# A decoder kernel whose first expert stage gathers its second half inside the self attention, with unused dense products in the expert tiles

## The chip, the cores and the metric

The kernel runs on one core of one Trainium2 chip. Its time is the device time of one execution in microseconds. Engines are named TensorE (PE in the profile), VectorE (DVE), ScalarE (ACT), GpSimd (POOL) and SyncE (SP).

## What is computed

Two decoder layers over 32 sequences of 128 rows with 128 features, x[32, 128, 128]. Each layer adds to x a self attention, a cross attention and a feed-forward part, each of the layer-normed x. The change touches the feed-forward part of layer 0, a mixture of 8 experts with the two best per row, and the self attention of layer 1:

```python
logits = jnp.einsum('btd,de->bte', x, Wg) + bg
top2_vals, top2_idx = jax.lax.top_k(logits, 2)
scores = jax.nn.softmax(top2_vals, axis=-1)
h = jnp.einsum('btd,edh->bteh', x, W1) + b1[None, None]
h = jax.nn.gelu(h, approximate=False)
y = jnp.einsum('bteh,ehd->bted', h, W2) + b2[None, None]
out = jnp.einsum('bted,bte->btd', y, combine)      # combine: scores at the two chosen experts
return _layer_norm(x + out, gamma, beta)
```

The self attention of layer 1 has 16 heads of 64 with one shared key and value head, a causal mask, and a layer norm before and behind it.

## The kernel before

The residual x lies in SBUF (`xres`) for the whole kernel. Five functions run one after the other: `layer0_attention`, `layer0_experts`, `layer1_self_attention`, `layer1_cross_attention`, `layer1_experts`. Between two of them all engines meet in barriers and the semaphores are cleared (`phase`).

**`layer0_experts`** (profile names e_...) norms all rows into `xn`, chooses two experts per row, and works out for each (row, expert) pair an address in a sorted table, so that 128 rows of one expert lie together. This is done in two halves of 16 sequences. GpSimd scatters the rows into `slots_in` in DRAM (L870). Then 80 tiles of 128 rows, 40 for each half, are streamed, eight in a turn, ten turns. `stream_turn` writes out a turn: before tiles 0 and 4 `turn_tiles` (L1180) turns four loaded tiles of 128x128 f32 into a PSUM bank; `up` (L1190, L1191) multiplies a tile with the expert's first matrix as 16 products, two tiles ahead; ScalarE does GELU and a cast (L1101, L1104), VectorE the low part (L1037); `down` (L1202, L1203) has 13 products. On TensorE a turn begins with loading ten expert offsets from SBUF into registers. Ahead of the first tile stand four unused 128x512 f32 products (`WARM`, L1220). SyncE loads the tiles and saves the results to `slots_out` (L825, L829).

Once the first half's results are saved, GpSimd gathers for four sequences at a time the two result rows of each row (`yg`, L883), and VectorE adds them, weighted with `gate`, to `xn` into `acc` (`combine`, L1051). Four of the eight such groups are added in turns 6 to 9 of the stream, the other four behind the last tile, since their results are then only complete.

**`layer1_self_attention`** (s_...) takes four sequences a turn as slots, eight turns. The order of each engine's work is made by `timetable` from estimated lengths and is the same in each turn; `run` writes out turn 0's part, loops over turns 1 to 7 and writes out the late rest. Stages that belong to the turn before are called with i - 1. Each slot has four norms (`norm` on VectorE, `power` on GpSimd L1329, then `centre` L1376 or `gain_and_add` L1384, L1388); the first of them reads `acc` and finishes the expert part. VectorE further does `queries_low`, `keys_low`, four `row_max` (L1406) and four `total`; GpSimd four `scale` (L1342, 128x512) and two `shift` (L1337). GpSimd's order around the change, with the group in brackets, is in each slot: scale(2), shift(1), power(2), scale(3), scale(0), power(3), scale(1), shift(0), power(0), power(1). On VectorE row_max(2) and row_max(3) are followed by gain_and_add(0), then keys_low.

`Steps` counts VectorE's instructions on a semaphore, so that an instruction can wait for an earlier one of its own engine; in a loop the awaited value is computed in a register (L92).

Of the kernel before, what the change touches and what calls it, by code (L numbers as in the profile page):

```python
# [78 lines left out]
class Steps:  # L79
# [14 lines left out]
    def enter(self, turn, per_turn):  # L94
        self.base, self.n, self.turn, self.per_turn = self.n, 0, turn, per_turn

    def leave(self, turns):
        assert self.n == self.per_turn, self.n
        self.base, self.n, self.turn, self.per_turn = self.base + turns * self.per_turn, 0, 0, 0
# [50 lines left out]

def run(eng, order, turns, stages, steps=None, per_turn=0):


    def call(name, s, i, group):
        stages[name](s, i) if group is None else stages[name](s, i, group)

    for name, s, late, group in order:
        if not late:
            call(name, s, 0, group)
    with eng.Fori(1, turns) as i:  # L160
        if steps:
            steps.enter(i - 1, per_turn)
        for name, s, late, group in order:
            call(name, s, i - 1 if late else i, group)
    if steps:
        steps.leave(turns - 1)
    for name, s, late, group in order:
        if late:
            call(name, s, turns - 1, group)
# [533 lines left out]

def layer0_experts(nc, a, xres, acc, xs, ys):

# [12 lines left out]
    HID4 = CH * P  # L718
    WARM = 4
    STRIDE = 4 * HID4  # L720
    BIG = 3.0e38
    with phase(nc) as ctx:
        def sb(name, shape, dt=F32):
            return ctx.enter_context(nc.sbuf_tensor(f"e0_{name}", shape, dt))

        def sem(name):
# [7 lines left out]
        stat, mom, rstd = sb("stat", [P, NSEQ, 6]), sb("mom", [P, NSEQ, 2]), sb("rstd", [P, NSEQ])  # L734
        xn, xt = sb("xn", [P, NSEQ, P]), sb("xt", [P, 2, TG * P])
        logit, rest, top = sb("logit", [P, NSEQ, E]), sb("rest", [P, SB, E]), sb("top", [P, NSEQ, 8])
# [8 lines left out]
                                             sb("slot_lo", [P, SB, KEPT], I32), sb("slot_tile", [P, SB, KEPT], I32))  # L745
        address = sb("address", [P, NSEQ, KEPT], I32)
        above, share = sb("above", [P, NSEQ, E]), sb("share", [P, NSEQ, E])
        gap, ratio, scale = sb("gap", [P, NSEQ]), sb("ratio", [P, NSEQ]), sb("scale", [P, NSEQ])
        same, gate = sb("same", [P, NSEQ, KEPT, E]), sb("gate", [P, NSEQ, KEPT])
        staged, wts = sb("staged", [P, WR, HID4]), sb("wts", [P, E, 2, 2, HID4], F16)  # L750
# [51 lines left out]
        def _(sp):  # L802
# [38 lines left out]
            for r in range(RING):  # L841
                save(HALVES * TURNS - 1, r)

        @block.gpsimd
        def _(pool):
# [28 lines left out]

            for b in range(QUADS):
                h = b // (QUADS // HALVES)
                if b % (QUADS // HALVES) == 0:
                    for r in range(RING):
                        pool.wait_ge(y_out[r], 16 * ((h + 1) * TURNS + 1))
                pool.wait_ge(combined, b + 1)  # L880
                for q in range(QUAD):
                    for k in range(KEPT):
                        pool.indirect_dma_start(yg[:, b % CR, q, k, :], None, ys[0:(h + 1) * TILES * P, :],  # L883
                                                bass.IndirectOffsetOnAxis(ap=address[:, b * QUAD + q, k:k + 1], axis=0)
                                                ).then_inc(gathered[b % CR], 16)

        @block.vector
        def _(dve):
# [157 lines left out]
            def combine(b):  # L1046
                dve.wait_ge(gathered[b % CR], 16 * QUAD * KEPT * (b // CR + 1))
                for k in range(KEPT):
                    for q in range(QUAD):
                        n = b * QUAD + q  # L1050
                        m = dve.scalar_tensor_tensor(acc[:, n, :], yg[:, b % CR, q, k, :], gate[:, n, k:k + 1],  # L1051
                                                     xn[:, n, :] if k == 0 else acc[:, n, :], ALU.mult, ALU.add)
                    if k < KEPT - 1:
                        steps.mark(m)
                        steps.after()
                m.then_inc(combined, 1)

            stream(dve, TURNS, x_low, hidden_low, results)
            for i in range(TURNS, 2 * TURNS):
                stream_turn(i, i == 2 * TURNS - 1, x_low, hidden_low, results)  # L1060
                if i > TURNS:
                    combine(i - TURNS - 1)
            for b in range(TURNS - 1, QUADS):
                combine(b)

# [47 lines left out]
        def _(pe):  # L1113
# [62 lines left out]
            def turn_tiles(i, r):  # L1176
                pe.wait_ge(rows_in[r], i * 16 + 16)
                pe.wait_ge(xl_ready, i * RING + (r + 1))
                for j in range(TG):
                    m = pe.transpose(turned[r][:, j * P:(j + 1) * P], xg[:, r, j, :], ident[:, :])  # L1180
                m.then_inc(rows_ps, 1)
# [37 lines left out]
            for _ in range(WARM):  # L1219
                pe.matmul(bank[6][:, :], ident[:, :], xn[:, 0:TG, :].rearrange("p j d -> p (j d)"), start=True, stop=True)  # L1220
            turn_tiles(0, 0)
# [7 lines left out]

def layer1_self_attention(nc, a, xres, acc):  # L1230

# [5 lines left out]
    D = 64  # L1237
    NORMS = 4
    with phase(nc) as ctx:
        def sb(name, shape, dt=F32):  # L1240
            return ctx.enter_context(nc.sbuf_tensor(f"s1_{name}", shape, dt))

        def sem(name):
# [16 lines left out]
        pt, total, rcp = sb("pt", [P, SL, H * P]), sb("total", [P, SL, H]), sb("rcp", [P, SL, H])  # L1260
        aot = sb("aot", [P, SL, HC, P])
        bank = [[ctx.enter_context(nc.psum_tensor(f"s1_bank{s}{b}", [P, 512], F32)) for b in range(2)]
                for s in range(SL)]
# [5 lines left out]
                   ("shifted", "aot_ps"))  # L1269
        NLOADS = 12  # L1270

        def normed(n, before, use, length):
# [48 lines left out]
        def _(pool):  # L1321
# [22 lines left out]

            run(pool, order["pool"], TURNS, {"power": power, "shift": shift, "scale": scale})

        @block.vector
        def _(dve):
# [6 lines left out]
            dve.tensor_scalar(wq[:, :], wq[:, :], 1.0 / D, None, ALU.mult).then_inc(consts, 1)  # L1355
            steps = Steps(dve, vsteps)

            def normed_rows(s, i, n):
# [51 lines left out]
            def total_and_reciprocal(s, i, g):  # L1410
# [9 lines left out]
                "norm": norm, "centre": centre, "gain_and_add": gain_and_add, "queries_low": queries_low,  # L1420
                "keys_low": keys_low, "row_max": row_max, "total": total_and_reciprocal}, steps, SL * 14)

# [1035 lines left out]
def decoder(nc, a, scratch, out):  # L2458
    xs = nc.dram_tensor("slots_in", (256 * P, P), F32, kind="Internal").ap()
    ys = nc.dram_tensor("slots_out", (256 * P, P), F32, kind="Internal").ap()  # L2460
    with nc.sbuf_tensor("xres", [P, NSEQ, P], F32) as xres:
        layer0_attention(nc, a, xres, scratch, xs)
        with nc.sbuf_tensor("acc", [P, NSEQ, P], F32) as acc:
            layer0_experts(nc, a, xres, acc, xs, ys)
            layer1_self_attention(nc, a, xres, acc)
        layer1_cross_attention(nc, a, xres)
        layer1_experts(nc, a, xres, xs, ys, out)
# [81 lines left out]
```

## Time and profile before

| | us |
|---|---|
| median of 3 runs | 2428.75 |
| lowest, highest | 2415.67, 2451.76 |
| the profiled execution | 2424.02 |
| its span, first to last instruction | 2422.2 |

All rows below come from the one profiled execution, so sums made from them are to be set against 2424.02. Mean granted clock of TensorE over it: 0.774 of full speed. Times in rows count from the span's start.

### The profile page before, as it was taken

How to read it: one execution, taken by the hardware profiler on the slowest of the kernel's cores; microseconds unless marked ns; L12 is line 12 of the kernel's file. 1: busy time of each engine (PE TensorE's matmuls, PEld its weight loads, DVE VectorE, ACT ScalarE, POOL GpSimd, SP SyncE). 2: the span in 40 equal slices, each digit the busy share in tenths (PEclk: the TensorE clock that was granted, in tenths of full speed). 3: DMA queues.
4: the chain of work that ended last, by engine and by line, in shares of the span. 5: the costliest groups of instructions: out<-in, count | busy, mean ns of one | idle time of the engine just before them, and what ended most of it. 6: DMA issues, size and time to landing. Idle time of an engine off the chain costs nothing. (4 is left out here: it accounts for less than half of the span.)

```text
span 2422.2 us, 50392 instructions
## 1 busy us (share of the span) xinstructions
PE 1733.8 (72%) x14854; PEld 1227.0 (51%) x14855; DVE 1577.0 (65%) x5503; ACT 1286.8 (53%) x3522; POOL 843.7 (35%) x964
## 2 busy tenths in 40 slices
PE   4888999659999905888888747777777754188730
PEld 3666666546666604555555534445445433166520
DVE  1777777452222315888888769898888877366742
ACT  1888888213333403666666647777777742344310
POOL 1000000264012153455545422332223225773646
PEclk8999999555586957999999956766666665599965
DMA  5011110031011120000000000000000001565531
GB/s 134 34 47 40 40 75 39 22 105 56 27 44 50 46 60 5 2 0 0 0 0 0 0 14 6 4 5 4 4 5 4 2 21 59 188 216 186 185 100 56
DMA packets 101260, 114.05 MB, mean 47 GB/s; under 512 B 25938, under 2 KB 70298, under 8 KB 99106
## 3 DMA queue, kind: packets, MB, share of 16 engines
q1 hardware_dynamic: 79650, 70.92, 9.5%
q0 software_dynamic: 12288, 25.19, 3.3%
q10 hardware_dynamic: 9216, 16.78, 1.9%
q8 instruction: 35, 0.57, 0.1%
q14 instruction: 71, 0.58, 0.1%
HBM read 59.32 MB, written 53.49 MB: 47 GB/s over the span
## 5 line engine op out<-in xcount | busy, mean ns | idle before, releaser
L1666 POOL TENSOR_TENSOR c_sc<-c_over,c_ex 128x512 f32<-128x512 bf16 x128 | 149.0, 1164 | 368.6 <-DVE c_over L1743 368.6
L1807 ACT ACTIVATE c_ex<-c_sc,c_nmx 128x128 f32<-128x128 f32 x512 | 163.6, 390 | 83.2 <-POOL c_sc L1666 78.1
L1448 ACT ACTIVATE s_ex<-s_bank,s_nmx 128x128 f32<-128x128 f32 x512 | 149.4, 396 | 97.7 <-DVE s_nmx L1406 97.7
L1037 DVE TENSOR_TENSOR e_hl<-e_hidden,e_hh 128x512 f16<-128x512 f32 x80 | 55.4, 692 | 206.0 <-ACT e_hh L1104 204.3
L519 ACT ACTIVATE eh<-eh,nmx 128x128 f32<-128x128 f32 x512 | 163.9, 397 | 24.9 <-DVE nmx L446 24.8
L1894 PE MATMUL c_bank<-c_ident,c_sc 128*128 128x128 f32 x512 | 118.9, 376 | 68.5 <-POOL c_sc L1666 67.8
L1342 POOL TENSOR_TENSOR s_ex<-s_ex,s_rcp 128x512 f32<-128x512 f32 x128 | 135.4, 1058 | 83.7 <-DVE s_rcp L1417 83.2
L372 POOL TENSOR_TENSOR rstd<-mom,neghalf 128x1 f32<-128x1 f32 x64 | 35.3, 551 | 363.0 <-DVE mom L423 363.0
L2075 POOL DMA_INDIRECT e_yg<-slots_out,e_address x128 | 123.6, 966 | 104.0 <-DMA slots_out<-e_yo 53.0
L883 POOL DMA_INDIRECT e_yg<-slots_out,e_address x64 | 63.2, 988 | 249.6 <-issue 152.4
L2065 POOL DMA_INDIRECT slots_in<-e_xn,e_address x128 | 127.4, 995 | 53.0 <-issue 38.7
L1728 DVE MATCH_REPLACE8 c_rest<-c_top,c_sc 128x128 f32<-128x128 f32 x512 | 135.4, 276 | 2.1 <-issue 2.1
L1101 ACT ACTIVATE e_hidden<-e_bank 128x512 f32<-128x512 f32 x80 | 47.8, 598 | 166.9 <-PE e_bank L1191 166.9
L1720 DVE MAX8 c_top<-c_sc 128x8 f32<-128x128 f32 x512 | 111.1, 279 | 27.1 <-ACT c_sc L1797 26.0
L1894 PEld LDWEIGHTS c_bank<-c_ident,c_sc 128*128 128x128 f32 x512 | 79.8, 191 | 96.4 <-issue 92.3
L1329 POOL TENSOR_TENSOR s_rstd<-s_mom,s_neghalf 128x1 f32<-128x1 f32 x128 | 70.4, 550 | 156.0 <-DVE s_mom L179 155.8
L1736 DVE MAX8 c_next<-c_rest 128x8 f32<-128x128 f32 x512 | 110.6, 278 | 4.9 <-DVE c_rest L1728 4.9
L1190 PE MATMUL e_bank<-e_xh,e_wts 128*128 128x128 f16 x640 | 111.1, 266 | 1.5 <-DVE e_xl L1032 1.5
L1454 ACT COPY s_pt<-s_bank 128x512 f32<-128x512 f32 x128 | 80.0, 626 | 41.8 <-PE s_bank L1520 41.8
L441 DVE TENSOR_TENSOR eh<-bank,btab 128x512 f32<-128x512 f32 x128 | 87.6, 684 | 22.2 <-PE bank L628 22.2
L2415 PE MATMUL e_bank<-e_xh,e_wts 128*128 128x128 f16 x512 | 73.8, 237 | 33.7 <-DVE e_xl L2232 13.7
L1480 PE MATMUL s_bank<-s_xt,s_wq 128*128 128x128 f32 x512 | 73.0, 301 | 33.1 <-ACT s_xt L1430 33.1
(418 smaller groups left out, 5541.9 us busy)
## 6 DMA issues: line engine op xcount, KB each, us to landing
e_xg<-slots_in SPq DMA_DIRECT2D x84, 256.0 KB, 2.7
slots_in<-zeros SPq DMA_DIRECT2D x16, 1024.0 KB
slots_out<-e_yo ACTq DMA_DIRECT2D x64, 256.0 KB
slots_out<-e_yo SPq DMA_DIRECT2D x20, 256.0 KB
e_staged<-in_L_ffn_W SPq DMA_DIRECT2D x16, 256.0 KB, 3.8
e_staged<-in_L_ffn_keys SPq DMA_DIRECT2D x16, 256.0 KB, 3.5
e_staged<-in_L_ffn_values SPq DMA_DIRECT2D x16, 256.0 KB, 3.5
slots_in<-e_xn,e_address POOLq DMA_INDIRECT x192, 2.2
```

Source lines behind the costliest of these rows:

```text
L519: m = act.activation(eh[:, s, h * P:(h + 1) * P], eh[:, s, h * P:(h + 1) * P], ACT.Exp, bias=nmx[:, s, h:h + 1])
L1190: pe.matmul(out, weight(v, 0, w, c), x[:, r, cols], start=n == 0, stop=False)
L1342: pool.tensor_tensor(e, e, rcp[:, s, g * HG:(g + 1) * HG].unsqueeze(2).to_broadcast([P, HG, P]), ALU.mult).then_inc(t.p.sem[s], 1)
L1448: m = act.activation(ex[:, s, h * P:(h + 1) * P], bank[s][g % 2][:, h % HG * P:(h % HG + 1) * P], ACT.Exp, bias=nmx[:, s, h:h + 1])
L1666: pool.tensor_tensor(sc[:, s, g * 512:(g + 1) * 512].rearrange("p (h k) -> p h k", h=HG), over[:, s, :, :], ex[:, s, :].rearrange("p (h k) ...
L1720: m = dve.max(top[:, s, h, :], sc[:, s, h * P:(h + 1) * P])
L1728: m = dve.match_replace(rest[:, s, h % HG, :], top[:, s, h, :], sc[:, s, h * P:(h + 1) * P], -3.0e38)
L1736: m = dve.max(next_[:, s, h, :], rest[:, s, h % HG, :])
L1807: m = act.activation(ex[:, s, h % HG * P:(h % HG + 1) * P], sc[:, s, h * P:(h + 1) * P], ACT.Exp, bias=nmx[:, s, h:h + 1])
L1894: m = pe.transpose(bank[s][g % 2][:, j * P:(j + 1) * P], sc[:, s, h * P:(h + 1) * P], ident[:, :])
L2065: pool.indirect_dma_start(xs, bass.IndirectOffsetOnAxis(ap=address[:, q, k:k + 1], axis=0), xn[:, q, :], None).then_inc(scattered[b // HBA ...
L2075: pool.indirect_dma_start(yg[:, b % CR, q, k, :], None, ys[0:(b // (HSEQ // QUAD) + 1) * TILES * P, :], bass.IndirectOffsetOnAxis(ap=addre ...
```

## The change

- `layer0_experts` no longer gathers or adds the second half (groups 4 to 7). It normalises straight into the buffer that was `acc`, adds the first half in place, and hands `address` and `gate` on. SyncE waits at its end for the last saves.
- `layer1_self_attention` gathers sequence 16 + (i-1)*4 + s in turn i (1 to 4), slot s, one indirect DMA behind scale of group 1 and one behind group 3, and adds it in turn i + 1 behind row_max of group 3, two operations with a wait for each. The first norm of that sequence is in turn i + 3.
- For this, turns 1 to 5 of VectorE and GpSimd are written out; their loops cover turns 6 and 7. The other engines' loops stay.
- `turn_tiles` issues two 128x512 f32 products ahead of its four transposes, which write the same bank and overwrite them. The four of `WARM` read `staged` in place of `xn`.

```diff
@@ run
-def run(eng, order, turns, stages, steps=None, per_turn=0):
+def run(eng, order, turns, stages, steps=None, per_turn=0, written=0, beside=None):
...
-    with eng.Fori(1, turns) as i:
+    if steps:
+        steps.enter(0, per_turn)
+    for i in range(1, 1 + written):
         if steps:
-            steps.enter(i - 1, per_turn)
+            steps.again(i - 1)
+        for name, s, late, group in order:
+            call(name, s, i - 1 if late else i, group)
+            beside(name, s, i, group)
+    with eng.Fori(1 + written, turns) as i:
+        if steps:
+            steps.again(i - 1)
@@ layer0_experts, sync
             for r in range(RING):
                 save(HALVES * TURNS - 1, r)
+            for r in range(RING):
+                sp.wait_ge(y_out[r], 16 * (HALVES * TURNS + 1))
@@ layer0_experts, gpsimd
-            for b in range(QUADS):
-                h = b // (QUADS // HALVES)
-                if b % (QUADS // HALVES) == 0:
-                    for r in range(RING):
-                        pool.wait_ge(y_out[r], 16 * ((h + 1) * TURNS + 1))
+            for r in range(RING):
+                pool.wait_ge(y_out[r], 16 * (TURNS + 1))
+            for b in range(QUADS // HALVES):
@@ layer0_experts, vector
-                        m = dve.scalar_tensor_tensor(acc[:, n, :], yg[:, b % CR, q, k, :], gate[:, n, k:k + 1],
-                                                     xn[:, n, :] if k == 0 else acc[:, n, :], ALU.mult, ALU.add)
+                        m = dve.scalar_tensor_tensor(xn[:, n, :], yg[:, b % CR, q, k, :], gate[:, n, k:k + 1],
+                                                     xn[:, n, :], ALU.mult, ALU.add)
...
-            for b in range(TURNS - 1, QUADS):
-                combine(b)
@@ layer0_experts, tensor, turn_tiles
                 pe.wait_ge(xl_ready, i * RING + (r + 1))
+                for _ in range(DENSE):
+                    pe.matmul(turned[r][:, :], ident[:, :], staged[:, 0, :],
+                              start=True, stop=True)
@@ layer1_self_attention, gpsimd
+            def gather(name, s, i, g):
+                if name == "scale" and g % 2 and i <= GATHERS:
+                    n, k = (i - 1) * SL + s, g // 2
+                    if i > HELD:
+                        pool.wait_ge(combined[s], KEPT * (i - HELD))
+                    pool.indirect_dma_start(yg[:, i % HELD, s, k, :], None, ys[:, :], bass.IndirectOffsetOnAxis(
+                        ap=address[:, FIRST + n, k:k + 1], axis=0)).then_inc(gathered[s], 16)
+
+            run(pool, order["pool"], TURNS, {"power": power, "shift": shift, "scale": scale}, written=GATHERS + 1,
+                beside=gather)
@@ layer1_self_attention, vector
+            def combine(name, s, i, g):
+                if name == "row_max" and g == NG - 1 and i > 1:
+                    n = (i - 2) * SL + s
+                    x = acc[:, FIRST + n, :]
+                    dve.wait_ge(gathered[s], 16 * KEPT * (i - 1))
+                    for k in range(KEPT):
+                        dve.scalar_tensor_tensor(x, yg[:, (i - 1) % HELD, s, k, :], gate[:, FIRST + n, k:k + 1], x,
+                                                 ALU.mult, ALU.add).then_inc(combined[s], 1)
+                        dve.wait_ge(combined[s], KEPT * (i - 2) + k + 1)
```

Constants: `DENSE` = 2, `GATHERS` = 4, `HELD` = 2, `KEPT` = 2, `FIRST` = 16. `DENSE` stands in `layer0_experts` alone.

## Rows read from the trace of the kernel before

**Rows 1.** The page, part 1: each engine's busy us (share of the span) xinstructions.

```profile
PE 1733.8 (72%) x14854; PEld 1227.0 (51%) x14855; DVE 1577.0 (65%) x5503; ACT 1286.8 (53%) x3522; POOL 843.7 (35%) x964
```

**Rows 2.** Windows, expert stage: length, busy PE, PEld, DVE, ACT, POOL, PEclk, DMA share, GB/s.

```profile
548.70:848.90 300.20, 294.78 (x2364) 193.50 (x2364) 85.25 (x142) 106.27 (x176) 56.51 (x56) 0.68 0.14 44
```

**Rows 3.** Timeline, TensorE, expert stage: start us, us, line, operation, [idle before <-releaser].

```profile
654.97 1.11 PE L1180 MATMUL e_bank<-e_ident,e_xg 128*128 128x128 f32 x4
...
672.68 1.11 PE L1180 MATMUL e_bank<-e_ident,e_xg 128*128 128x128 f32 x4
...
685.67 0.66 PE L1180 MATMUL e_bank<-e_ident,e_xg 128*128 128x128 f32 x4 [1.02 <-issue]
...
697.42 0.66 PE L1180 MATMUL e_bank<-e_ident,e_xg 128*128 128x128 f32 x4
...
710.65 0.65 PE L1180 MATMUL e_bank<-e_ident,e_xg 128*128 128x128 f32 x4 [1.50 <-issue]
```

**Rows 4.** Waits, expert stage: engine line <- releaser: us in total, times, longest us.

```profile
PE e_bank L1180 <- issue: 6.3, 6, 1.5
```

**Rows 5.** Windows of 4 us, TensorE alone, expert stage and the products ahead of it.

```profile
540.00:544.00 4.00, 2.71 (x8) 0.82 0.49 176
...
672.00:676.00 4.00, 4.00 (x32) 0.68 0.23 74
...
712.00:716.00 4.00, 4.00 (x30) 0.52 0.40 117
```

**Rows 6.** Timeline, end of the expert stage and start of the self attention.

```profile
848.88 0.69 DVE L1044 COPY e_yo<-e_bank 128x512 f32<-128x512 f32 x1 [1.54 <-PE e_bank L1203]
...
850.65 1.14 DVE L1051 SCALAR_TENSOR_TENSOR acc<-e_yg,e_gate,acc 128x128 f32<-128x128 f32 x4
...
852.40 0.95 POOL L883 DMA_INDIRECT e_yg<-slots_out,e_address  x1 [33.71 <-DVE acc L1051]
...
891.52 0.95 POOL L883 DMA_INDIRECT e_yg<-slots_out,e_address  x1 [0.30 <-issue]
...
895.15 1.14 DVE L1051 SCALAR_TENSOR_TENSOR acc<-e_yg,e_gate,acc 128x128 f32<-128x128 f32 x4
...
901.78 0.35 SPq L1316 DMA_DIRECT2D s_wq<-in_s_wq  x1
```

**Rows 7.** Windows, two slots of the self attention; columns as in rows 2.

```profile
1060.80:1074.50 13.70, 11.48 (x114) 8.09 (x114) 12.04 (x34) 9.13 (x28) 7.26 (x10) 1.00 0.00 0
1088.30:1104.20 15.90, 13.11 (x114) 9.35 (x114) 12.86 (x34) 9.12 (x28) 7.24 (x10) 0.89 0.00 0
```

**Rows 8.** Timeline of VectorE, self attention; last, line L1376: ns min/median/max, starts.

```profile
920.04 0.34 DVE L1376 TENSOR_SCALAR s_xn<-xres,s_mom,s_rstd 128x128 f32<-128x128 f32 x1 [0.79 <-POOL s_rstd L1329]
...
1071.74 0.34 DVE L1384 SCALAR_TENSOR_TENSOR s_y<-acc,s_mom,s_rows 128x128 f32<-128x128 f32 x1
1072.20 0.35 DVE L1388 SCALAR_TENSOR_TENSOR xres<-s_y,s_rstd,xres 128x128 f32 x1
...
1088.34 1.16 DVE L1376 TENSOR_SCALAR s_xn<-xres,s_mom,s_rstd 128x128 f32 x1
...
L1376 DVE TENSOR_SCALAR s_xn<-s_xn,s_mom,s_rstd x32: 347/706/709, 922.1 to 1360.5; 128x128 f32<-128x128 f32 x32
```

**Rows 9.** The tile e_yg in the last stage: ns min/median/max, first and last start.

```profile
L2075 POOL DMA_INDIRECT e_yg<-slots_out,e_address x128: 941/947/1415, 2215.6 to 2411.3; - x128
L2253 DVE SCALAR_TENSOR_TENSOR xres<-e_yg,e_gate,xres x128: 337/346/421, 2253.3 to 2418.1; 128x128 f32<-128x128 f32 x128
```

**Rows 10.** Timeline of GpSimd, self attention.

```profile
1079.37 1.04 POOL L1342 TENSOR_TENSOR s_ex<-s_ex,s_rcp 128x512 f32<-128x512 f32 x1 [1.65 <-DVE s_rcp L1417]
...
1084.42 0.55 POOL L1329 TENSOR_TENSOR s_rstd<-s_mom,s_neghalf 128x1 f32<-128x1 f32 x1 [1.68 <-DVE s_mom L179]
...
1088.38 1.04 POOL L1342 TENSOR_TENSOR s_ex<-s_ex,s_rcp 128x512 f32<-128x512 f32 x1 [0.25 <-DVE s_rcp L1417]
```

**Rows 11.** Timeline of TensorE, the products ahead of the expert stage.

```profile
535.79 6.49 PE L1220 MATMUL e_bank<-e_xn,e_ident 128*128 128x512 f32 x8 [0.48 <-DVE e_whose L987]
```

## What I expect of the change

> **What bounds the kernel now.** I read the page first, for the engines' shares, then the windows of the first expert stage, TensorE's timeline there, the timeline of the stage's end, and last the self attention. No engine bounds the whole span: TensorE is busy for 72% and VectorE for 65% [rows 1]. The two stages that the change touches have different limits.
>
> In the streamed part of the first expert stage (548.7 to 848.9, 300.2 us) TensorE is busy for 294.78 us while VectorE has 85 and ScalarE 106; its mean granted clock is 0.68, a mix of the two levels, 1.2 GHz (0.50) and 2.4 GHz (1.00) [rows 2]. So (1.00 - 0.68) x 2 x 300.2 = 192 us of it ran at 1.2 GHz. What that costs is read from the starts of the transposes, one group for four tiles: 654.97 to 672.68 is 17.7 us at the low level, 685.67 to 697.42 is 11.7 us at the high one [rows 3], a ratio of 1.51. At the high level there is a pause at the start of a turn, 1.02 and 1.50 us [rows 3], six of them in all with 6.3 us [rows 4]; at the low level none shows. The clock rose in the 4 us that begin at 672, right behind a group of transposes, and had fallen in those that begin at 712, right behind the pause of 1.50 us [rows 3, 5].
>
> The stage's end is a tail in which TensorE does nothing and GpSimd gathers: the last result is copied at 848.88, the second half's 32 gathers are issued from 852.40 to 891.52, one each 1.25 us, VectorE adds the last four sequences by 896.29, and the next stage's first load is issued at 901.78 [rows 6].
>
> In the self attention VectorE sets the pace. A slot (one sequence) takes 13.70 us, with 12.04 us of VectorE; the rest is mostly its waits for its own results. GpSimd has 7.26 us, TensorE 11.48 us at 1.00 [rows 7]. In each turn of four slots one is longer, here 15.90 us, with the clock at 0.89 [rows 7].
>
> **Part 1, the tail goes.** The second half's gathers and 32 of the 64 additions leave the stage. What now ends it is the last save: GpSimd's first gather of the second half at 852.40 marks its landing. The additions that stay (two groups of four, the second at 850.65) end at 851.79 [rows 6], just before it. From the last VectorE work to the next stage's first load lay 901.78 - 896.29 = 5.5 us of barriers, which stay. New first load: 852.4 + 5.5 = 857.9, so the part is worth 901.78 - 857.9 = 43.9 us. The SyncE waits that are added wait for that same landing. The setup loads and copies of the self attention move as a whole. Bounds: 42 to 45.
>
> **Part 2, the additions come back in the self attention.** VectorE gets 32 scalar_tensor_tensor, two a slot in 16 slots, each followed by a wait for itself. One takes 0.34 us, and from the start of one to the start of the next that depends on it is 0.46 us (1071.74 to 1072.20) [rows 8]; I take 0.48. VectorE is in order and has no hole at that place, so a slot grows by 2 x 0.48 = 0.96 us: 16 x 0.96 = 15.4 us. Queued behind are the next slot's gain_and_add and the present one's keys_low, for which TensorE's scores wait; all of it shifts together. Bounds: 32 x 0.34 = 11 if all self-waits lie in holes, 32 x 0.71 = 23 if each meets a scale of GpSimd as the centring of s_xn does (0.706 us) [rows 8].
>
> The waits for `gathered` find rows issued a turn earlier, and those for `combined` on GpSimd an addition of the turn before; I cost both at nothing. If they were late, a turn's slots would each show a wait.
>
> **Part 3, the gathers on GpSimd.** Each costs 0.95 us (up to 1.42) [rows 9], and starts lie 1.25 apart [rows 6]. They stand behind scale of groups 1 and 3. Behind group 3 GpSimd was idle for 1.65 us before 1079.37, and behind group 1 comes one shift and then 1.68 us idle before the power at 1084.42 [rows 10]. 1.25 us fits both with 0.40 to spare, so I cost it at nothing. Without that cover it would be 32 x 1.25 = 40 us. The work that is hidden so lies on GpSimd's queue alone; the DMA engines are idle in this stage.
>
> Would such a gather stretch VectorE's work, or be stretched by it? In the last stage 128 gathers run amid VectorE additions of the same shape: these take 346 ns in the median and 421 at most, and the gathers 947 and 1415 [rows 9]. So hardly. The Trainium skill ("SBUF — State Buffer", "SBUF: two separate sides") speaks against the change: a DMA issued by GpSimd cannot write its descriptors while VectorE holds the shared port pair, and it quotes 3100 ns in place of 620. By that figure, an estimate, 32 gathers would each be late by some 2 us and the sum would lose up to 64 us. No row of a gather here shows it. That GpSimd and VectorE block each other does show: the centring operation with the source s_xn takes 706 ns in the median where its least is 347 [rows 8].
>
> **Part 4, turns written out.** In the looped turns the slot 0 centring takes 1.16 us in place of 0.35, its least: at 1088.34 it meets GpSimd's scale of 1.04 us at 1088.38 [rows 8, 10]. This is the one place a turn where VectorE had to compute a wait's value in a register right ahead of it. Behind it comes the long slot of 15.90 us. In written turns the values are constants. In turn 0, which is written out already, it takes 0.34 at 920.04 [rows 8]. Over five turns that returns between nothing and 5 x 2.2 (15.90 - 13.70) = 11 us; since the added work moves the two engines against each other anyway, I take 4.
>
> **Part 5, the dense products.** 20 groups of transposes (one in the lead, two in each of nine turns, one in the last) get two 128x512 f32 products each. Their like are the four ahead of the stage: 6.49 us from 535.79 [rows 11]. With 0.82 as the clock from 540 to 544 [rows 5] the level changed near 541.4, so 5.6 us went at 1.2 GHz and 0.85 at 2.4 GHz: 5.6 + 2 x 0.85 = 7.3 for four, 1.8 us each with the last one's modelled end, 1.7 without. Two cost 3.4 us at the low level and 1.7 at the high one. TensorE has no hole for them, so all of it is on the path: 20 x 1.7 = 34 us at the high level.
>
> What they can return is the low clock. Wholly at 2.4 GHz the stage would be 300.2 - 192 x (1 - 1/1.51) = 300.2 - 65 = 235 us, plus four more pauses of about 1.05 that the low level hid, 239. With the products 239 + 34 = 273. The four products ahead of the stage raised the clock after 5.6 us from rest, and four transposes of 1.11 us sufficed after a steady stream [rows 3, 5, 11], so two products in that stream should raise it each time. Falls will stay: the pause comes ahead of the turn's first products, and it precedes the fall at 712. I take four falls, each healed within 4 us, for the products run right behind: 4 us at the low level lose 2 us, 8 together. 273 + 8 = 281, against 300.2: 19 us. Bounds: 27 (no fall) and 9 (the fall lasts until the second group, four tiles at 17.7 in place of 11.7, in three more turns).
>
> **Sum**, against the profiled execution's 2424.0: 2424.0 - 43.9 + 15.4 - 4 - 19 = 2372.5. I add 2 for a gather or a clock that now and then misses its hole: 2375. The median of the runs shown is 2428.75, 4.7 above the profiled execution, and they reach from 2415.67 to 2451.76, as a share of low clock that varies from run to run would make them; 2375 is 2.2% under the median. A change of 2% (to 2380) is about what a measurement of this kernel tells from none.
>
> **Rivals.**
> - *The clock does not answer.* The products cost 64% x 3.4 + 36% x 1.7 = 2.8 us a group, 56 us, and raise nothing: 2424 + 56 - 43.9 + 15.4 - 4 = 2448, slower than before. It decides where the stage's clock stays under about 0.80. The rises behind much shorter groups [rows 3, 5] speak against it. Chance 0.05.
> - *TensorE's clock falls in the self attention.* VectorE's extra 0.96 us a slot leaves TensorE idle that much longer, and the long slot shows what a fall costs: 2.2 us. In all 16 slots 35 us: 2410; in some of them, 2385 to 2400. For it: the clock falls in long slots already. Against: the added hole lies elsewhere in the slot than the one that precedes that fall. Chance 0.13.
> - *Gathers miss their holes.* At twice their time, 1.9 + 0.3 between two = 2.2 us, each is late by 2.2 - 1.65 = 0.55, 18 us: 2393. The last stage's gathers speak against it [rows 9]. Chance 0.10. (This is the mechanism of the Trainium skill's page above.)
> - *All of it goes well.* No falls in the expert stage (8 less), part 4 whole (7 less), self-waits in holes (4 less): 2375 - 19 = 2356. Chance 0.22.
>
> The forecast case, 2366 to 2384, has 0.50. The range of 2355 to 2400 leaves out the first rival (0.05), the second's far end (0.06) and what of the fourth lies below 2355 (0.08). Faster by over 2% (under 2380): the fourth's 0.22 and 0.34 of the forecast's 0.50, 0.56. Within 2%: 0.42. Slower by over 2% (above 2477) needs the low clock throughout: 0.02.
>
> **What would show it.** Right: first load of the self attention about 9 us behind the last result; no second-half gather before it; expert stage near 281 us with a clock above 0.9; slots of 14.7 us in turns 2 to 5 and 13.7 behind; gathers under 1.4 us. Wrong: a granted clock under 0.9 in the expert stage, slots of 16 us with a clock under 0.95, a scale or power that starts late behind a gather, VectorE waiting for `yg`.

## The result

The changed kernel takes 2353.9 us (median of 4 runs, 2347.76 to 2355.31) against 2431.82 us before (4 runs, 2415.67 to 2451.76). The ratio is 0.9671, interval 0.9596 to 0.9746: 3.3% faster. 2375 was predicted, with a range of 2355 to 2400; the median lies 1 us below its low end. The direction was right, the gain was 78 us where 54 was forecast.

The profiled executions stand at 2424.0 and 2355.1 us.

**The expert stage's stream** is 33 us shorter. One window for each kernel, from the first transposes to the last product (length, busy PE, PEld, DVE, ACT, POOL, then the clock); first before, then after:

```profile
542.10:848.90 306.80, 298.97 (x2401) 195.97 (x2399) 86.64 (x144) 110.22 (x181) 61.59 (x61) 0.68 0.14 45
```

```profile
541.50:815.10 273.60, 262.82 (x2477) 170.12 (x2475) 87.13 (x144) 110.22 (x181) 56.89 (x59) 0.98 0.16 50
```

The clock went from 0.68 to 0.98. TensorE's timeline after, at the high level, across one whole turn (L1188 the dense products, four instructions for two of them; L1191 the transposes):

```profile
686.04 1.98 PE L1188 MATMUL e_bank<-e_staged,e_ident 128*128 128x512 f32 x4 [1.02 <-issue]
...
687.86 0.60 PE L1191 MATMUL e_bank<-e_ident,e_xg 128*128 128x128 f32 x4
...
698.90 1.98 PE L1188 MATMUL e_bank<-e_staged,e_ident 128*128 128x512 f32 x4
...
712.88 1.98 PE L1188 MATMUL e_bank<-e_staged,e_ident 128*128 128x512 f32 x4 [1.06 <-issue]
```

From one group to the next it is 12.86 us in the middle of a turn and 13.98 where the pause lies (1.06 us); before it was 11.75 in the middle of a turn at the high level, 12.99 and 13.23 where pauses of 1.02 and 1.50 us lay, and 17.7 at the low level [rows 3]. From the start of the products to the transposes is 1.82 us.

**The tail** is gone. Timeline at the stage's end, after; it answers to [rows 6]:

```profile
815.06 0.69 DVE L1054 COPY e_yo<-e_bank 128x512 f32<-128x512 f32 x1 [1.58 <-PE e_bank L1214]
...
815.66 2.30 DVE L1061 SCALAR_TENSOR_TENSOR acc<-e_yg,gate,acc 128x128 f32<-128x128 f32 x8
...
815.77 0.34 SPq L839 DMA_DIRECT2D slots_out<-e_yo  x1
...
819.39 0.35 SPq L1332 DMA_DIRECT2D s_wq<-in_s_wq  x1
```

From the last copy to the next stage's first load are 4.3 us where there were 52.9: 48.6 us, not 43.9.

**The self attention** grew by 3 us in all (489.9 from its first load to its last work before, 492.8 after). Windows of one slot with additions and of the five turns 1 to 5, after; then the same five turns before. They answer to [rows 7]:

```profile
948.30:962.70 14.40, 11.50 (x114) 8.16 (x115) 12.89 (x37) 9.16 (x27) 9.30 (x12) 1.00 0.03 9
...
892.40:1178.90 286.50, 230.55 (x2243) 163.46 (x2262) 254.43 (x693) 183.15 (x541) 177.84 (x232) 0.99 0.03 8
```

```profile
974.30:1258.60 284.30, 234.61 (x2261) 165.81 (x2262) 246.81 (x661) 183.07 (x541) 145.05 (x200) 0.98 0.00 0
```

The slot is 14.4 us long where 14.7 was expected, and VectorE has 12.89 us in it. The turns as a whole took 2.2 us more. The clock, 0.98 before, is 0.99.

### The profile page after: what moved, and what is told of

It reads as the page before. It is cut to its first block and busy times, and to the rows that moved or that the text cites. A ratio compares the mean times of both kernels' runs of the same rounds, so it can differ in the third digit from the quotient of the medians.

```text
span 2353.4 us, 50038 instructions
## 1 busy us (share of the span) xinstructions
PE 1686.0 (72%) x14899; PEld 1193.5 (51%) x14935; DVE 1575.7 (67%) x5503; ACT 1286.7 (55%) x3522; POOL 842.0 (36%) x964
## 5 line engine op out<-in xcount | busy, mean ns | idle before, releaser
L2111 POOL DMA_INDIRECT e_yg<-slots_out,e_address x128 | 123.1, 962 | 106.2 <-DMA slots_out<-e_yo 54.3
L2451 PE MATMUL e_bank<-e_xh,e_wts 128*128 128x128 f16 x512 | 73.6, 237 | 34.5 <-DVE e_xl L2268 13.5
L1448 DVE TENSOR_REDUCE s_total<-s_ex 128x4 f32<-128x512 f32 x128 | 87.2, 681 | 10.8 <-ACT s_ex L1484 10.5
L893 POOL DMA_INDIRECT e_yg<-slots_out,address x32 | 31.1, 971 | 175.4 <-issue 123.3
```

The costliest lines, as they stand in the source:

```text
L2451: m = pe.matmul(bank[2 + r % 2][:, cols], weight(e[j], w), x[:, r % XR, cols], start=n == 0, stop=n == 2)
```

## The experiments

Times are medians against the kernel before in the same set of runs; stage lengths are read from the traces.

### The two halves of the change alone

The first adds to the kernel before only this; the second takes it out of the changed kernel.

```diff
             def turn_tiles(i, r):
                 pe.wait_ge(rows_in[r], i * 16 + 16)
                 pe.wait_ge(xl_ready, i * RING + (r + 1))
+                for _ in range(DENSE):
+                    pe.matmul(turned[r][:, :], ident[:, :], staged[:, 0, :],
+                              start=True, stop=True)
```

> The kernel before with the two dense products in each group of transposes and nothing else. As the prediction had it (1.7 us a group on the path, four falls): 19 us faster. As the changed kernel's trace now suggests (a group spacing of 12.9 in place of 11.7 us, so 1.2 us a group, three falls of 3.4 us): about 33 us faster, streamed stage 267 us in place of 300, granted clock there 0.97. If the clock does not answer: 32 us slower.

Measured: 2388.0 against 2427.8 us, 40 us faster, ratio 0.9828 (0.9759 to 0.9897). The windows of its streamed part:

```profile
538.70:812.50 273.80, 262.84 (x2477) 170.26 (x2475) 87.28 (x144) 110.17 (x181) 57.61 (x59) 0.98 0.16 50
```

The stage lasted 411.3 us in place of 443.2, 31.9 less. So the second reading holds, with the same 0.98 of clock as in the changed kernel. The medians' 40 us contain the spread of the runs before, 2412 to 2440.

```diff
-    WARM, DENSE = 4, 2
+    WARM, DENSE = 4, 0
```

> The changed kernel without its dense products: the second half's gathers and additions moved, the turns written out. As the prediction had it (43.9 of the tail, less 15.4 for the additions, plus 4 for the written turns): 32 us faster. As the changed trace suggests (48.6 of the tail, less 3 in the self attention): 40 to 46 us faster. Streamed stage with the clock of the kernel before, 0.6 to 0.7. A third reading: the 6 us that the cross attention took longer in the changed kernel come from the move, then they show here too and 38 remain.

Measured: 2391.8 against 2427.8 us, 36 us faster, ratio 0.9828 (0.9754 to 0.9902). Between the first and the second reading; the runs reach from 2379 to 2400. In the profiled one, the slowest of them, the clock was lower yet than before:

```profile
538.60:863.50 324.90, 317.13 (x2401) 206.77 (x2399) 87.91 (x147) 110.16 (x181) 60.43 (x60) 0.61 0.14 43
```

The two halves' ratios multiply to 0.966, the whole has 0.967: within the intervals the gains add, and nothing shows that the halves touch one another. On the third reading the traces are divided. The cross attention took 588.7 us before and 594.7 after, and 595.6 in this trace, as that reading asks. But it took 595.5 in a kernel below in which nothing was moved, and 587.8 and 588.3 in two kernels that have the move. So the 6 us come without the move too and stay away with it; as seven of the nine traces with the move have 592.6 or more and one of the three without, whether the move makes them likelier is open.

### How many products, and where

```diff
-    WARM, DENSE = 4, 2
+    WARM, DENSE = 4, 1
```

> The changed kernel with one dense product in a group in place of two. If each product simply costs its time at the high clock and one raises the clock as well as two: 20 x 0.6 = 12 us faster than the changed kernel. If the second is needed to raise the clock at once after a fall or to keep it from falling: more low stretches, a clock of 0.85 to 0.93 in the streamed stage, and 0 to 15 us slower than the changed kernel.

Measured: 2339.6 us (2334.0 to 2348.5), ratio 0.9623 (0.9554 to 0.9692) to before; the changed kernel's runs in their own set were 2347.8 to 2355.3. That is 14 us less by the medians, but of two sets whose ratios' intervals overlap; what the traces show is the 8 us of the stream below. Windows of the streamed part, and starts of the groups (two instructions are one product):

```profile
543.30:808.80 265.50, 254.31 (x2439) 167.62 (x2437) 87.15 (x144) 110.19 (x181) 58.48 (x60) 0.94 0.16 52
...
699.48 1.12 PE L1188 MATMUL e_bank<-e_staged,e_ident 128*128 128x512 f32 x2
...
712.62 1.12 PE L1188 MATMUL e_bank<-e_staged,e_ident 128*128 128x512 f32 x2 [1.07 <-issue]
...
724.62 1.12 PE L1188 MATMUL e_bank<-e_staged,e_ident 128*128 128x512 f32 x2
```

Spacings of 13.1 and 12.0 us, and a stream of 265.5 us against 273.6. The clock is 0.94: 34 us were spent low, 24 of them from 548 to 572, until the rise behind the third group; with two products the clock rose behind the second. The saving outweighs it. So the first reading had the direction, and the second had a clock near this one; neither had the price of a product.

Three products:

```diff
-    WARM, DENSE = 4, 2
+    WARM, DENSE = 4, 3
```

> The changed kernel with three dense products a group. The spacing of groups in the middle of a turn was 11.7 us with none, 12.0 with one and 12.9 with two, at the high clock. If the first product only fills time in which TensorE had waited for its instructions, and each further one costs its full 0.85 us: 13.7 us, stage 20 x 0.85 = 17 us longer than with two. If the cost grows in proportion to the number (0.6 each): 13.5. If more products prevent the falls altogether, up to 5 us of it come back.

Measured: 2364.7 us in its one run. Windows and starts:

```profile
541.20:831.00 289.80, 279.25 (x2515) 177.44 (x2513) 87.39 (x144) 110.16 (x181) 57.31 (x59) 0.98 0.15 47
...
608.55 2.84 PE L1188 MATMUL e_bank<-e_staged,e_ident 128*128 128x512 f32 x6 [1.06 <-issue]
...
622.26 2.84 PE L1188 MATMUL e_bank<-e_staged,e_ident 128*128 128x512 f32 x6
```

13.71 us in the middle of a turn, and a stream of 289.8 us, 16.2 more than with two. The spacings with none, one, two and three products are 11.75, 12.00, 12.86 and 13.71: the first costs 0.25 us, each further one the full 0.85. The first reading holds. What the first fills is seen in TensorE's timeline at the high level, in the starts of the second product (`down`) of three tiles in a row, first before, then in the changed kernel:

```profile
699.63 0.28 PE L1202 MATMUL e_bank<-e_wts,e_hh 128*128 x2
...
702.37 0.28 PE L1202 MATMUL e_bank<-e_wts,e_hh 128*128 x2
...
705.25 0.28 PE L1202 MATMUL e_bank<-e_wts,e_hh 128*128 x2
```

```profile
690.01 0.28 PE L1213 MATMUL e_bank<-e_wts,e_hh 128*128 x2
...
692.66 0.28 PE L1213 MATMUL e_bank<-e_wts,e_hh 128*128 x2
...
695.31 0.28 PE L1213 MATMUL e_bank<-e_wts,e_hh 128*128 x2
```

Before, it is 2.74 and 2.88 us from tile to tile; behind dense products 2.65 and 2.65. Over the whole stream the 26 such steps that before has at the high level lie between 2.65 and 2.91 us, with a median of 2.77, and all 59 of the changed kernel are 2.65. So TensorE falls behind what it can do, by a tenth or two a tile. That a product which keeps it streaming for 0.85 us lets its instructions get ahead is argued from these rows, and fits the four spacings. The lead outlasts a group: in the kernel of the next experiment groups without products, each behind a group with two, keep a median of 2.65 too. Three products did not prevent the falls (clock 0.98 as with two).

Two products, but only at the start of a turn:

```diff
-                for _ in range(DENSE):
+                for _ in range(DENSE if r == 1 else 0):
```

> The changed kernel with the two products only in the group at the start of a turn, none in the middle (10 groups and the lead fall to 10). If the groups right behind the pause do all the work: the clock stays near 0.97 and 10 x 1.2 = 12 us are saved. If a fall shortly behind them then lasts the whole turn: each costs 12 us, and with three falls the time is 10 to 25 us above the changed kernel's.

Measured: 2345.0 us (2342.5 to 2354.5), ratio 0.9660 (0.9588 to 0.9732). Windows: the stream, then 4 us stretches around the start of one turn, and at the next (TensorE's columns are the first ones):

```profile
538.10:812.70 274.60, 258.73 (x2441) 168.12 (x2439) 86.61 (x144) 110.22 (x181) 57.98 (x60) 0.94 0.16 50
...
601.00:605.00 4.00, 3.86 (x8) 1.82 (x9) 0.27 (x1) 0.00 (x0) 0.00 (x0) 0.57 0.42 131
...
605.00:609.00 4.00, 4.00 (x43) 2.64 (x42) 1.38 (x2) 1.80 (x3) 0.00 (x0) 1.00 0.00 0
...
629.00:633.00 4.00, 4.00 (x15) 2.03 (x13) 0.00 (x0) 0.33 (x1) 0.00 (x0) 0.59 0.39 131
```

TensorE's timeline in the first of these stretches:

```profile
601.14 3.42 PE L1188 MATMUL e_bank<-e_staged,e_ident 128*128 128x512 f32 x4 [1.53 <-issue]
604.36 0.89 PE L1191 MATMUL e_bank<-e_ident,e_xg 128*128 128x128 f32 x4
```

The stream took 274.6 us, as long as with all groups. The clock fell once in nearly every turn, right behind the pause and while the products ran (0.57 and 0.59), and was back at 1.00 in the next stretch. Neither reading came out: the products behind the pause heal the fall at once, but the fall nearly doubles their own length (3.2 us from their start to the transposes instead of 1.8), and the pauses are longer, 1.5 us where the changed kernel has 1.0 to 1.1. Together they ate what the missing groups saved: a turn takes 27.3 us, and 26.8 in the changed kernel where no fall lies. That the median is 9 us under the changed kernel's is not explained by this stage and lies within the ratios' intervals.

### The turns written out, and the additions

The kernel before with `written=5` for VectorE and GpSimd, `run` as in the change but without `beside`:

```diff
-            run(pool, order["pool"], TURNS, {"power": power, "shift": shift, "scale": scale})
+            run(pool, order["pool"], TURNS, {"power": power, "shift": shift, "scale": scale}, written=5)
```

> The kernel before with turns 1 to 5 of the self attention written out for VectorE and GpSimd, and nothing moved. If the computed wait value is what makes the slot 0 centring meet GpSimd's scale: its 1.16 us become 0.35 in turns 1 to 5 and stay 1.16 in turns 6 and 7, no slot over 14 us in turns 1 to 5, and these five turns take 275 us in place of 284. If the gathers or additions of the changed kernel did that by shifting the engines: 1.16 us in every turn and 284 us.

Measured: one run, 2425.6 against 2445.3 us, which by itself says little. The trace says more: windows of turns 1 to 5, and the slot's first centring in them (ns min/median/max); then the same line before:

```profile
975.10:1250.20 275.10, 229.87 (x2263) 162.45 (x2262) 243.88 (x662) 183.26 (x541) 144.86 (x200) 1.00 0.00 0
...
L1386 DVE TENSOR_SCALAR s_xn<-xres,s_mom,s_rstd x20: 344/346/348, 975.1 to 1236.3; 128x128 f32<-128x128 f32 x20
```

```profile
L1376 DVE TENSOR_SCALAR s_xn<-xres,s_mom,s_rstd x21: 345/347/1223, 974.3 to 1258.6; 128x128 f32 x21
```

275.1 us in place of 284.3, no operation above 348 ns in place of up to 1223, and all slots between 13.7 and 13.9. In turns 6 and 7, still looped, it took 1165 and 1168 ns and slots of 16.1 and 15.8 came back. The whole self attention was only 6.2 us shorter, since what lies before these five turns took 0.8 us more and what lies behind them 2.2. The first reading holds: it is the written form, not the moved work.

The changed kernel with the gathers and without the additions:

```diff
-                    for k in range(KEPT):
-                        dve.scalar_tensor_tensor(x, yg[:, (i - 1) % HELD, s, k, :], gate[:, FIRST + n, k:k + 1], x,
-                                                 ALU.mult, ALU.add).then_inc(combined[s], 1)
-                        dve.wait_ge(combined[s], KEPT * (i - 2) + k + 1)
+                    dve.sem_inc(combined[s], KEPT)
```

> The changed kernel with the second half's gathers kept and its 32 additions left out (so the expert part of sequences 16 to 31 is missing in the output). If the additions alone make a slot 0.6 us longer: slots of 13.75 us in turns 2 to 5 in place of 14.35. If a part of it is the gathers' (waits, GpSimd's time): slots of 14 us in turns 1 to 4.

Windows of one slot and of turns 1 to 5:

```profile
958.40:972.10 13.70, 11.46 (x114) 8.11 (x114) 12.17 (x34) 9.13 (x28) 9.31 (x12) 1.00 0.04 10
...
889.50:1166.00 276.50, 231.35 (x2261) 163.51 (x2261) 243.68 (x660) 182.63 (x541) 177.79 (x232) 0.99 0.03 8
```

The slot is 13.70 us with 9.31 us on GpSimd, so in the slot the gathers cost nothing (the five turns are 1.4 us longer than in the kernel with written turns alone, the whole self attention 1.1 us shorter). The self attention took 482.7 us against 492.8: the additions cost 10.1 us, 0.63 a slot. The first reading holds. Its one run took 2341.2 us.

### GpSimd's drain at the end of the stage

Before, GpSimd's drain at the barrier (L55) started when its sequencer had issued all gathers, and lasted this long (ns, start):

```profile
L55 POOLq DRAIN  x1: 23021/23021/23021, 877.4 to 877.4; - x1
```

877.4 + 23.0 = 900.4: it ended 7.9 us behind the last gather (892.5) and 4.1 us behind VectorE's last addition (896.29). So the 5.5 us that the prediction took for barriers were 4.1 of GpSimd's drain and 1.4 of barriers. Two kernels put gathers back at this place:

```diff
+            pool.wait_ge(combined, QUADS // HALVES + CR)
+            for r in range(RING):
+                pool.wait_ge(y_out[r], 16 * (2 * TURNS + 1))
+            for q in range(1):
+                pool.indirect_dma_start(yg[:, 0, q // 2, q % 2, :], None, ys[0:TILES * P, :],
+                                        bass.IndirectOffsetOnAxis(ap=address[:, q // 2, q % 2:q % 2 + 1], axis=0)
+                                        ).then_inc(gathered[0], 16)
```

The second has `range(8)`; in both VectorE waits for `gathered` at its end. One gather:

> The changed kernel with one unused gather issued by GpSimd behind the last save, at the end of the expert stage, and VectorE waiting for it. If GpSimd's drain in front of the barrier takes some 8 us behind a gather, however few there were: from the last save's landing to the next stage's first load 1 + 8 + 1.4 = 10 us, where the changed kernel has 1.5. If the drain only waits for the landing of the gather: 1 + 2.5 + 1.4 = 5 us.

Eight:

> The same with eight unused gathers. If the drain's length goes with the number of gathers issued before it (ring entries to be taken back), it is longer than behind one gather: 10 for the gathers themselves and more than with one behind them. If it is a fixed 8 us: 8 x 1.25 + 8 + 1.4 = 19 us. If it waits for the landing alone: 14 us.

They took 2351.3 and 2373.2 us, one run each, which is too coarse for this; the traces tell. With one gather (timeline, then the drain):

```profile
815.29 0.94 POOL L900 DMA_INDIRECT e_yg<-slots_out,address  x1 [36.91 <-DVE acc L1068]
...
825.58 0.34 SPq L1340 DMA_DIRECT2D s_wq<-in_s_wq  x1
...
L55 POOLq DRAIN  x1: 9156/9156/9156, 815.1 to 815.1; - x1
```

With eight, the last of them:

```profile
823.68 0.94 POOL L900 DMA_INDIRECT e_yg<-slots_out,address  x1 [0.30 <-issue]
...
834.49 0.35 SPq L1340 DMA_DIRECT2D s_wq<-in_s_wq  x1
...
L55 POOLq DRAIN  x1: 15154/15154/15154, 818.0 to 818.0; - x1
```

The drain ends 8.0 us behind the one gather and 8.6 behind the eighth; behind the 32 before it was 7.9. So it ends a nearly fixed time behind the last gather; the time does not go with their number and is longer than the wait for the landing alone would be. In both kernels the reading of a fixed 8 us comes nearest: 11.1 and 20.3 us from the last save's landing to the next load, where it had 10 and 19. With a single gather in this place the next stage's first load comes 13.8 us behind the last copy (811.74), in place of 4.3: 9.5 us for one gather. In the changed kernel the drain of the first half's gathers lies under the stream (771.2 to 789.6, again 7.9 us behind its last gather). A small one came up elsewhere, at the end of the self attention:

```profile
L55 POOLq DRAIN  x1: 18389/18389/18389, 771.2 to 771.2; - x1
...
L55 POOLq DRAIN  x1: 3281/3281/3281, 1310.8 to 1310.8; - x1
```

The second row is 3.3 us where that barrier had 0.7 before, and the cross attention starts 4.0 us behind the self attention in place of 1.75: 2.2 us lost. In all nine traces with the move these are 3.6 to 4.0 us, in the three without 1.7 to 2.1.

### The best of it together

One product a group, and turns 1 to 6 written out:

```diff
-    WARM, DENSE = 4, 2
+    WARM, DENSE = 4, 1
...
-written=GATHERS + 1
+written=TURNS - 2
...
-                if name == "row_max" and g == NG - 1 and i > 1:
+                if name == "row_max" and g == NG - 1 and 1 < i <= GATHERS + 1:
```

> The changed kernel with one dense product a group and turns 1 to 6 of the self attention written out in place of 1 to 5. If both gains stand and add: 14 us for the product, as measured before, and 1 to 2 us for turn 6 (its slot 0 centring of 1.16 us and the slots of 14.8 to 16 us gone), so 2338 to 2341 us against the changed kernel's 2354. If the written turn brings nothing beyond what varies: 2340 to 2348.

Measured: 2335.2 us (2325.0 to 2343.9) against 2433.8, ratio 0.9576 (0.9510 to 0.9641): 4.2% faster than before and the lowest median of all, though its interval overlaps the one with one product alone. It lies 3 us below the first reading's 2338 to 2341; the medians cannot choose between the readings, but the trace shows the first one's cause. Slots of 13.7 us in turns 6 and 7, and a self attention of 487.8 us against 491.9 with one product alone.

## Why the prediction was off

The mechanisms were those named and each term had the right sign, but four of them were sized too low on the gain's side, the dense products by most. By its own steps (measured: tail and written turns from stage lengths and slots, the additions from the kernel without them, the dense products from the kernel with nothing else):

| step | predicted | measured |
|---|---|---|
| tail | 43.9 gained | 48.6 |
| additions | 15.4 lost | 10.1 |
| gathers on GpSimd | 0 | 0 |
| turns written out | 4 gained | 6.2 (9.2 in the five turns) |
| dense products and clock | 19 gained | 31.9 |
| allowance for missed holes | 2 lost | 0 seen |
| drain before the cross attention | no term | 2.2 lost |
| sum | 49.5 | 74.4 |

The profiled executions differ by 68.9; the rest is about the cross attention, 6.0 us longer in this one, which no term had.

- **The step that failed is in part 5**: "TensorE has no hole for them, so all of it is on the path: 20 x 1.7 = 34 us". The products last 1.8 us as costed, but a group with two came 1.1 us later in the middle of a turn and 1.0 where the pause lies, not 1.7. Busy for 294.78 of 300.2 us [rows 2] does not mean that TensorE waits for nothing: the profile's matmul ends are modelled, and the tiles took up to 2.88 us where 2.65 is possible. That its instructions came no faster is the likely reason, argued above. Counted from the second group, as the 281 was, the stream lasts 266.9 us (548.2 to 815.1). Three terms make it up. Without products and all at the high level it is 242: nine spacings of 11.75, nine of 13.0 and 19.7 behind the last group's start at 829.2; 239 was taken. The products add 20, where 34 was taken. The low clock was three short stretches of 6.8, 3.4 and 3.4 us, which at a ratio of 1.51 add 5, where 8 was taken. 242 + 20 + 5 = 267. Apart from this, the lower bound of 9 in part 5 does not follow from its words: three more turns at 17.7 in place of 11.7 us lose 18, not 10.
- **Part 1** took the way from VectorE's last addition to the next load, 5.5 us, for barriers that stay. 4.1 of it was GpSimd's drain behind its last gather, which went with the gathers. The landing came 2.1 us behind the save's issue, where GpSimd's first gather, 2.8 behind it, had been taken to mark it; that is the other 0.6 us. A look at what each engine does between the last work and the barrier would have told.
- **Part 2** had the self-waits right. Inserted time from the first addition to what follows is 0.91 us:

```profile
959.30 0.73 DVE L1389 SCALAR_TENSOR_TENSOR acc<-s_yg,gate,acc 128x128 f32<-128x128 f32 x2
...
960.21 0.35 DVE L1419 SCALAR_TENSOR_TENSOR s_y<-acc,s_mom,s_rows 128x128 f32<-128x128 f32 x1 [0.18 <-DVE acc L1389]
...
960.59 0.35 DVE L1423 SCALAR_TENSOR_TENSOR xres<-s_y,s_rstd,xres 128x128 f32<-128x128 f32 x1
...
960.86 0.28 DVE L1437 TENSOR_TENSOR s_ktl<-s_bank,s_kth 128x128 f16<-128x128 f32 x1
```

The next two operations then came closer together: 0.38 from L1419 to L1423 and 0.27 to L1437, where it had been 0.46 and 0.51 (1071.74, 1072.20 [rows 8] and the row below). The last of them, `keys_low`, waits for ScalarE, which had meanwhile finished. VectorE "has no hole at that place" was wrong by 0.3 us a slot.

```profile
1072.71 0.29 DVE L1402 TENSOR_TENSOR s_ktl<-s_bank,s_kth 128x128 f16<-128x128 f32 x1
```

- **Part 3** was right, with 0.48 us to spare where 0.40 was thought. Times of all gathers and additions in the self attention (ns), and GpSimd's timeline in a slot:

```profile
L1366 POOL DMA_INDIRECT s_yg<-slots_out,address x32: 1010/1016/1019, 895.8 to 1114.4; - x32
...
L1389 DVE SCALAR_TENSOR_TENSOR acc<-s_yg,gate,acc x32: 342/348/352, 944.9 to 1160.8; 128x128 f32<-128x128 f32 x32
```

```profile
951.72 1.02 POOL L1366 DMA_INDIRECT s_yg<-slots_out,address  x1 [0.16 <-issue]
...
953.21 1.03 POOL L1358 TENSOR_TENSOR s_ex<-s_ex,s_rcp 128x512 f32<-128x512 f32 x1 [0.48 <-DVE s_rcp L1452]
...
956.28 1.01 POOL L1366 DMA_INDIRECT s_yg<-slots_out,address  x1 [0.16 <-issue]
...
958.27 0.56 POOL L1345 TENSOR_TENSOR s_rstd<-s_mom,s_neghalf 128x1 f32<-128x1 f32 x1 [0.48 <-DVE s_mom L190]
```

A gather takes 1.02 us in place of the 0.95 at the stage's end, 0.16 us lies before it, and the next scale or power still waited 0.48 us for VectorE. The 3100 ns that the Trainium skill ("SBUF — State Buffer", "SBUF: two separate sides") gives for a starved DMA of GpSimd, which the prediction had weighed, were not seen: the largest gather took 1019 ns though VectorE was busy for nine tenths of the slot, and the additions 352 ns at most. The page ties the wait to VectorE operations in a two-port mode; which operations of this kernel run so, if any, no trace here shows.
- **Part 4** had the cause right; the five turns gave back 9.2 us of the 11 at most, where 4 was taken, and the whole stage 6.2. In the changed kernel, turns 1 to 5:

```profile
L1411 DVE TENSOR_SCALAR s_xn<-xres,s_mom,s_rstd x20: 345/346/348, 892.4 to 1163.9; 128x128 f32<-128x128 f32 x20
```

- **Rivals.** The clock answered (0.98, not under 0.80). It did not fall more often in the self attention (0.99 over the five turns). The gathers met their holes. The good case, 2356, came about in part: falls came, but three short ones, and the additions and the written turns gave about what it gave them. What took the change beyond it were the price of the products and the drain, which no rival held. That the profiled execution, 2355.1, stands beside that 2356 is chance: the terms gained more, and the cross attention, with no part in the forecast, took 6 us back. The products and the additions were missed for one reason: an inserted operation was costed at its full time because the rows showed no idle time on its engine.

What stays open: why the clock falls behind one pause and not behind another of the same length. Over the streams of all twelve traces, each pause of 1.5 us or more that lay ahead of a group at the high level had a fall within 3 us of its end (13 of 13); of those of 1.0 to 1.1 us a third had one (21 of 63). For the rises, all ten in the streams of the three kernels without any product (before, the move alone, the written turns alone) came within 1.4 us behind a group of transposes. What it is in the transposes and the products that lifts the clock, their length, their type or that they run unbroken, was not tried: only 128x512 f32 products were.

## What to carry to other kernels

If TensorE's granted clock falls behind short pauses, a few unused products right behind the place where it pauses can pay for themselves; start with the fewest, for here the first cost 0.25 us and each further one all of its 0.85. Gathers at a stage's end cost more than their own time: ask for the drain that follows them, and put them into a stage where their engine idles. Before you cost an inserted operation at its full time, look whether what follows it waits for somebody else.

## What the hardware showed that I had not expected

- GpSimd's drain ends 7.9 to 8.6 us behind its last indirect DMA at the end of the expert stage, whether 1, 8 or 32 were issued there; at the end of the whole kernel, behind the last stage's gathers, it was only 2.2 us (2412.2 to 2414.5 before). Why is open.
- One 128x512 f32 product in a steady stream of 128-column products at 2.4 GHz costs 0.25 us, the second and third 0.86 and 0.85.
- A VectorE operation that began 0.04 us ahead of GpSimd's scale took 1.16 us in place of 0.35 [rows 8, 10], and in slot 0 whether the two met hung on whether the turn was looped or written out. Writing out does not exclude it: in the kernel with six written turns one centring of another slot took 1.22 us in a written turn. That it is the 40 ns register operation ahead of it was argued from the timeline; it was not tried by itself.
